# A multi-head attention stage: half-length minimum, work moved to GpSimd and ScalarE, transposes in the score banks

### Which function is being tuned?

```python
# L2: 12 heads of 32, per batch element n = m = 128
q = x @ Wq.T;  k = x @ Wk.T;  v = x @ Wv.T + bv          # 384 -> 384
a = einsum('bnhd,bmhd->bhnm', q, k) * 384**-0.5 + adj[:, None]
pad_mask = all(a == 0, axis=-1)                          # a row of zeros gives zero attention
a = nan_to_num(softmax(where(pad_mask[..., None], -inf, a), axis=-1))
o = einsum('bhnm,bmhd->bnhd', a, v).reshape(B, N, 384)
x = layernorm(x + o @ Wo.T + bo)                         # no gain or shift
```

### What was edited?

All of it is in the multi-head phase.

- The row minimum over 128 scores is replaced. GpSimd adds the two halves of each row (`a_half`), and VectorE takes the minimum of the 64 sums. The maximum is written negated at once, and one minimum and one compare-and-multiply replace three small operations.
- GpSimd also takes over x + bo (`keep_x`). ScalarE takes over the variance and the LayerNorm's output; VectorE has one small new operation for it (`out_shift`).
- x transposed goes from PSUM into `h_hi` on ScalarE directly, and VectorE subtracts from the bank itself, so the copy `h_f` and one cast go. `h_hi` and `h_lo` are double, and so are `y` and `ymv`.
- Normalised probabilities are written in place over the exponentials, not over the scores, and scores are stored in head order.
- Probabilities are transposed into the score banks, x into `rb` bank 1, V into `rb` bank 0.
- The output projection starts when the high part is there and uses the low part last; the first QK product does so with the input's low part.
- The orders in `half` are changed on all engines.

```diff
     return w.rearrange("(c p) n -> p c n", p=P)
-def split_product(pe, out, his, los, rhis, rlos, first=True, close=True, late=None):
+def split_product(pe, out, his, los, rhis, rlos, first=True, close=True, late=None, late_lo=None):
...
         with_rlos.append((hi, rlo))
     early = len(products)
     products += with_rlos
+    if late_lo:
+        late, early = late_lo, 2 * len(his)
+        products = products[0:early:2] + with_rlos + products[1:early:2]
     for i, (a, b) in enumerate(products):
         if late and i == early:
...
     return ra[:, (job + k) % 2, :]
 def e_bank(i):
-    return rb[:, (i if i < 3 else i + 1) % 2, :]
+    return sc[:, i, :]
 def v_bank():
+    return rb[:, 0, :]
+def x_bank():
     return rb[:, 1, :]
...
             heads = slice(HJ * i, HJ * (i + 1))
-            pool.tensor_tensor(a_s[b][:, heads], e_s[b][:, heads],
+            pool.tensor_tensor(e_s[b][:, heads], e_s[b][:, heads],
                                rd[b][:, heads].unsqueeze(2).broadcast_to([P, HJ, S]), ALU.mult).then_inc(p_ready, 1)
+    def halve(b, v):
+        pool.wait_ge(a_ready, R * (GB * v + b + 1))
+        pool.tensor_tensor(a_half[b][:], a_s[b][:, :, 0:S // 2], a_s[b][:, :, S // 2:S],
+                           ALU.add).then_inc(half_ready, 1)
+    def keep_x(it, p, v):
+        pool.wait_ge(x_loaded[p], base + 16 * it + 16)
+        pool.wait_ge(tp_ready, GB * (v + 1))
+        after(pool, wo_taken, GB * (v - 1))
+        pool.tensor_tensor(xres[p][:], xin[p][:], bo_row[:].unsqueeze(1).broadcast_to([P, GB, H]),
+                           ALU.add).then_inc(xin_free[p], 1)
     def out_norm(v):
         pool.wait_ge(yv_ready, v + 1)
+        after(pool, ynm_ready, v)
         pool.tensor_tensor(yr[:], yv[:], mhalf_c[:], ALU.pow).then_inc(yr_ready, 1)
     def half(it, k, has_prev, has_next):
...
             out_norm(v - 2)
         if has_prev:
             normalise(1, v - 1)
+        halve(0, v)
+        keep_x(it, k, v)
+        halve(1, v)
...
-    def open_visit(b, v, k):
+    def open_visit(b, p, v):
         act.wait_ge(tp_ready, GB * v + b + 1)
-        after(act, h_ready, GB * (v - 1) + b + 1)
-        act.activation(h_f[:, :, b, :], a_bank(5 + 2 * b, k)[:, 0:H].rearrange("p (c s) -> p c s", c=KC),
-                       ACT.Copy).then_inc(f_ready, 1)
+        after(act, v_done, GB * (v - 1))
+        act.activation(h_hi[p][:, :, b, :], x_bank()[:, 0:H].rearrange("p (c s) -> p c s", c=KC),
+                       ACT.Copy).then_inc(hh_ready, 1)
...
     def exps(part, b, v):
-        if part == 0:
-            act.wait_ge(nb_ready, GB * v + b + 1)
+        act.wait_ge(nb_ready, GB * v + b + 1)
+        after(act, et_done, 6 * (v - 1) + 3 * b + part + 1)
         for h in range(HJ * part, HJ * (part + 1)):
             act.activation(e_s[b][:, h], a_s[b][:, h], ACT.Exp, bias=nb[b][:, h:h + 1],
                            accum_out=esum[b][:, h:h + 1]).then_inc(e_ready, 1)
+    def out_variance(k, v):
+        act.wait_ge(ymv_ready, GB * (v + 1))
+        after(act, yr_ready, v)
+        act.activation(yv[:].unsqueeze(2), ymv[k][:, :, 1:2], ACT.Copy, bias=1e-5).then_inc(yv_ready, 1)
+    def output(it, p):
+        act.wait_ge(ynm_ready, 2 * it + p + 1)
+        act.wait_ge(stored[p], base + 16 * it + 16)
+        for b in range(GB):
+            i = act.activation(o[p][:, b], y[p][:, b], ACT.Identity, scale=yr[:, b:b + 1], bias=ynm[:, b:b + 1])
+        i.then_inc(o_ready, 1)
     def half(it, k, has_prev, has_next):
         v = n * it + k
         take_qk(0, k, v)
+        if has_prev:
+            exps(0, 1, v - 1)
+            exps(1, 1, v - 1)
         take_qk(1, k, v)
         if has_prev:
-            take_e(0, (0, 1), v - 1)
-            exps(0, 1, v - 1)
+            exps(2, 1, v - 1)
+            take_e(0, (0,), v - 1)
+        if not first(it):
+            out_variance(k, v - 2)
+        if has_prev:
+            take_e(0, (1,), v - 1)
+            take_e(0, (2,), v - 1)
         take_qk(2, k, v)
         if has_prev:
-            take_e(0, (2,), v - 1)
-            exps(1, 1, v - 1)
-            exps(2, 1, v - 1)
             take_o(0, k, v - 1)
-            take_e(1, (0, 1, 2), v - 1)
         if has_next:
-            open_visit(0, v + 1, k)
-        exps(0, 0, v)
-        if has_prev:
+            open_visit(0, 1 - k, v + 1)
+        if not first(it):
+            output(it - 1, k)
+        if has_prev:
+            take_e(1, (0,), v - 1)
+            take_e(1, (1,), v - 1)
+            take_e(1, (2,), v - 1)
             take_o(1, k, v - 1)
         if has_next:
-            open_visit(1, v + 1, k)
+            open_visit(1, 1 - k, v + 1)
+        exps(0, 0, v)
         exps(1, 0, v)
         exps(2, 0, v)
...
-    def open_visit(b, v):
-        dve.wait_ge(f_ready, GB * v + b + 1)
-        dve.tensor_copy(h_hi[:, :, b], h_f[:, :, b]).then_inc(hh_ready, 1)
+    def open_visit(b, p, v):
         dve.wait_ge(hh_ready, GB * v + b + 1)
-        dve.tensor_tensor(h_lo[:, :, b], h_f[:, :, b], h_hi[:, :, b].bitcast(F32), ALU.subtract).then_inc(h_ready, 1)
-    def keep_x(it, p, v):
-        dve.wait_ge(x_loaded[p], base + 16 * it + 16)
-        dve.wait_ge(tp_ready, GB * (v + 1))
-        dve.tensor_tensor(xres[p][:], xin[p][:], bo_row[:].unsqueeze(1).broadcast_to([P, GB, H]),
-                          ALU.add).then_inc(xin_free[p], 1)
+        dve.tensor_tensor(h_lo[p][:, :, b], x_bank()[:, 0:H].rearrange("p (c s) -> p c s", c=KC),
+                          h_hi[p][:, :, b].bitcast(F32), ALU.subtract).then_inc(h_ready, 1)
...
     def scale_scores(it, b, p, v):
         dve.wait_ge(adj_loaded[p], base + 16 * it + 16)
         dve.wait_ge(sc_ready, GB * v + b + 1)
+        after(dve, e_ready, HEADS * (GB * (v - 1) + b + 1))
+        after(dve, half_ready, GB * (v - 1) + b + 1)
         for r in range(R):
-            dve.scalar_tensor_tensor(a_s[b][:, KC * r:KC * (r + 1)], sc[:, r, 0:KC * S].rearrange("p (c s) -> p c s", c=KC),
+            dve.scalar_tensor_tensor(a_s[b][:].rearrange("p (c r) s -> p r c s", r=R)[:, r], sc[:, r, 0:KC * S].rearrange("p (c s) -> p c s", c=KC),
                                      SCALE, adjin[p][:, b].unsqueeze(1).broadcast_to([P, KC, S]),
                                      ALU.mult, ALU.add).then_inc(a_ready, 1)
     def find_max(b, v):
         dve.wait_ge(a_ready, R * (GB * v + b + 1))
-        dve.tensor_reduce(mx[b][:], a_s[b][:], AX_X, ALU.max).then_inc(mx_ready, 1)
-        dve.wait_ge(mx_ready, GB * v + b + 1)
-        dve.tensor_scalar(nb[b][:], mx[b][:], -1.0, None, ALU.mult).then_inc(nb_ready, 1)
+        dve.tensor_reduce(nb[b][:], a_s[b][:], AX_X, ALU.max, negate=True).then_inc(nb_ready, 1)
     def find_pads(b, v):
         u = GB * v + b
-        dve.tensor_reduce(mn[b][:], a_s[b][:], AX_X, ALU.min).then_inc(mn_ready, 1)
+        dve.wait_ge(half_ready, u + 1)
+        dve.tensor_reduce(mn[b][:], a_half[b][:], AX_X, ALU.min).then_inc(mn_ready, 1)
         dve.wait_ge(mn_ready, u + 1)
-        dve.tensor_scalar(zero[b][:], mn[b][:], 0.0, None, ALU.is_equal).then_inc(zero_ready, 1)
-        dve.wait_ge(zero_ready, u + 1)
-        dve.scalar_tensor_tensor(pad[b][:], mx[b][:], 0.0, zero[b][:], ALU.is_equal, ALU.mult).then_inc(pad_ready, 1)
-        dve.wait_ge(pad_ready, u + 1)
-        dve.tensor_scalar(keep[b][:], pad[b][:], -1.0, 1.0, ALU.mult, ALU.add).then_inc(keep_ready, 1)
+        dve.wait_ge(nb_ready, u + 1)
+        dve.tensor_tensor(low[b][:], nb[b][:], mn[b][:], ALU.min).then_inc(low_ready, 1)
     def sums(b, v):
         u = GB * v + b
         dve.wait_ge(e_ready, HEADS * (u + 1))
         dve.reciprocal(rec[:], esum[b][:]).then_inc(rec_ready, 1)
         dve.wait_ge(rec_ready, u + 1)
-        dve.wait_ge(keep_ready, u + 1)
-        dve.tensor_tensor(rd[b][:], rec[:], keep[b][:], ALU.mult).then_inc(rd_ready, 1)
+        dve.wait_ge(low_ready, u + 1)
+        dve.scalar_tensor_tensor(rd[b][:], low[b][:], 0.0, rec[:], ALU.is_lt, ALU.mult).then_inc(rd_ready, 1)
...
     def add_x(it, b, p, k, v):
         u = GB * v + b
         dve.wait_ge(wo_done, u + 1)
         dve.wait_ge(xin_free[p], it + 1)
-        dve.tensor_tensor(y[:, b], a_bank(4 + 4 * b, k)[:, 0:H], xres[p][:, b], ALU.add).then_inc(wo_taken, 1)
-    def out_stats(b, v):
+        after(dve, o_ready, 2 * it + p - 1)
+        dve.tensor_tensor(y[p][:, b], a_bank(4 + 2 * b, k)[:, 0:H], xres[p][:, b], ALU.add).then_inc(wo_taken, 1)
+    def out_stats(b, p, v):
         u = GB * v + b
         dve.wait_ge(wo_taken, u + 1)
-        dve.bn_stats(ystats[:, b], y[:, b]).then_inc(yst_ready, 1)
+        dve.bn_stats(ystats[:, b], y[p][:, b]).then_inc(yst_ready, 1)
         dve.wait_ge(yst_ready, u + 1)
         dve.sem_inc(dve_gate, 1)
-        dve.bn_aggr(ymv[:, b], ystats[:, b]).then_inc(ymv_ready, 1)
-    def variance(v):
-        dve.wait_ge(ymv_ready, GB * (v + 1))
-        dve.tensor_scalar(yv[:].unsqueeze(2), ymv[:, :, 1:2], 1e-5, None, ALU.add).then_inc(yv_ready, 1)
```

(223 more changed lines are left out.)

18 lines of the change are left out of this document (8 added, 10 removed).

### What did one profiled run look like?

How to read it: one execution, slowest core, us unless ns; L and a number is a source line. 1 busy time by engine, 2 the same in 40 slices (tenths; PEclk the granted TensorE clock), 3 DMA queues, 4 the chain that set the end, 5 groups by cost and what they waited for, 6 DMA issues and landing times. The chain is left out here.

```text
span 3118.8 us, 66783 instructions
## 1 busy us (share of the span) xinstructions
PE 2948.3 (95%) x22144; PEld 2867.8 (92%) x22144; DVE 2425.6 (78%) x5618; ACT 1843.3 (59%) x4851; POOL 1295.2 (42%) x1346
## 2 busy tenths in 40 slices
PE   8999999999969999999999996999999996999997
PEld 8999999999969999999999996888888885999997
DVE  6877778788775667666666666999999997788887
ACT  4444444444435666666666664777777775667676
POOL 1324233232323445445445442333333332667675
PEclk9999999999989999999999998999999998999999
DMA  3110111101011100110110110211111111122221
GB/s 129 33 47 29 43 38 40 39 29 52 29 47 46 42 29 24 39 32 24 35 34 25 35 34 28 71 35 47 37 45 37 45 41 39 51 66 63 64 66 54
DMA packets 123289, 135.84 MB, mean 44 GB/s; under 512 B 8015, under 2 KB 123227, under 8 KB 123229
## 3 DMA queue, kind: packets, MB, share of 16 engines
q1 hardware_dynamic: 123228, 135.07, 13.8%
HBM read 80.51 MB, written 54.53 MB: 43 GB/s over the span
## 5 line engine op out<-in xcount | busy, mean ns | idle before, releaser
L147 PE MATMUL g_pj<-g_w_hi,g_h_hi 128*128 128x384 f32 x2112 | 720.0, 341 | 4.4 <-DVE g_v_lo L1154 4.4
L147 PE MATMUL g_pj<-g_w_hi,g_h_lo 128*128 128x384 f32 x2112 | 712.6, 337 | 0.0
L147 PE MATMUL g_pj<-g_w_lo,g_h_hi 128*128 128x384 f32 x2112 | 484.2, 337 | 0.0
L147 PEld LDWEIGHTS g_pj<-g_w_hi,g_h_hi 128*128 128x128 f32 x2112 | 399.2, 189 | 8.3 <-DVE g_v_lo L1154 8.3
L147 PEld LDWEIGHTS g_pj<-g_w_hi,g_h_lo 128*128 128x128 f32 x2112 | 398.6, 189 | 0.0
L147 PEld LDWEIGHTS g_pj<-g_w_lo,g_h_hi 128*128 128x128 f32 x2112 | 379.0, 188 | 0.0
L1513 POOL TENSOR_TENSOR mh_a_s<-mh_e_s,mh_rd 128x512 f32<-128x512 f32 x192 | 194.4, 1041 | 421.4 <-DVE mh_rd L1663 421.4
L1154 DVE TENSOR_TENSOR g_v_lo<-g_pj,g_v_hi 128x384 fp32r<-128x384 f32 x384 | 209.4, 553 | 168.1 <-ACT g_v_hi L1003 166.7
L1571 ACT ACTIVATE mh_e_s<-mh_a_s,mh_nb 128x128 f32<-128x128 f32 x768 | 297.3, 396 | 7.9 <-DVE mh_nb L1645 7.9
L147 PE MATMUL g_pj<-g_h_hi,g_w_hi 128*128 128x256 f32 x1152 | 289.7, 281 | 2.4 <-DVE g_h_hi L484 2.4
L147 PE MATMUL g_pj<-g_h_hi,g_w_lo 128*128 128x256 f32 x1152 | 289.2, 281 | 0.0
(11 more groups left out here) (200 smaller groups left out, 8382.6 us busy)
## 6 DMA issues: line engine op xcount, KB each, us to landing
x<-o SPq DMA_DIRECT2D x96, 384.0 KB, 2.7
xin<-x SPq DMA_DIRECT2D x96, 384.0 KB, 3.5
xin<-in_x SPq DMA_DIRECT2D x32, 384.0 KB, 3.6
out_x<-o SPq DMA_DIRECT2D x32, 384.0 KB, 2.8
adjin<-in_adj SPq DMA_DIRECT2D x64, 128.0 KB, 3.2
adjin<-adj_t SPq DMA_DIRECT2D x64, 128.0 KB, 3.2
adj_t<-g_adj_t SPq DMA_DIRECT2D x32, 128.0 KB, 2.7
raw<-in_L_gnn_W_left SPq DMA_DIRECT2D x3, 576.0 KB, 4.5
```

What stands on the lines that cost most here:

```text
L147: last = pe.matmul(out, a, b, start=(first and i == 0), stop=(close and i == len(products) - 1))
```

### How fast was the old version?

| | before |
|---|---|
| median of three runs | 3120.92 us |
| time of the profiled execution | 3120.46 us |
| its span | 3118.8 us |
| TensorE busy over the span | 2948.3 us (95%) |
| VectorE | 2425.6 us (78%) |
| ScalarE | 1843.3 us (59%) |
| GpSimd | 1295.2 us (42%) |
| granted TensorE clock, mean | 0.983 |

### What happened to the run time?

Run time went down by 1.6%.

The changed kernel took 3070.82 us (median of 4 runs, 3069.96 to 3072.53) beside 3120.86 us for the kernel before (median of 4 runs): a ratio of 0.9838, interval 0.9827 to 0.985, so 50 us less. Its profiled execution took 3072.53 us, with a span of 3070.8 us.

A forecast was written before the change was run, and what follows sets the result against it. TensorE's work was taken to bound a visit at 20.6 us against about 22.0: at most 45 us over 32 visits, less 10 us of waits for ScalarE, gives 35 us gain and 3086 us, range 3066 to 3108.

The forecast's parts named there:

- VectorE and TensorE are nearly full, TensorE's work does not shrink, so the gain is its idle time: Multi-head phase: VectorE works 94.20 us of 100, TensorE 93.66; with the same matmuls and transposes, only TensorE's idle time is gained.
- With VectorE free, TensorE's wait for the low part vanishes: Output projection: TensorE's wait of 1.5 us per visit for the low part should vanish once VectorE loses 5.5 us of work.
- Six matmuls ahead of the low part help to hide the wait: Output projection: six matmuls placed before the low part's use, with VectorE free, should remove the 1.5 us wait per visit.
- A ceiling of 20.6 us a visit, a gain of at most 45 us: Multi-head phase: TensorE's 20.6 us a visit is the ceiling, against about 22.0 before; 1.4 x 32 = 45 us.
- About 0.3 us a visit, 10 us, come back as waits for ScalarE: Short TensorE waits between probability transposes, copy of the third QK bank and scores: about 0.3 us a visit, 10 us.
- The strongest way to the other side: ScalarE's fixed order makes TensorE wait 2 us a visit: Exponentials at a half's end, outputs ahead of second-element copies: TensorE waits 2 us per visit, near 3135 us; chance slower 0.09.
- VectorE's and the others' load: Work per visit: VectorE falls from 20.7 to about 15 us, ScalarE rises from 15.7 to 17, GpSimd from 7.3 to 12 or 13.

### Why was the prediction right, and where it was not?

**The result.** Predicted were 3086 us with a range of 3066 to 3108; measured were 3070.82. The direction and the range held. The gain was 50 us where 35 were forecast.

**Main cause of the measured outcome.** In the multi-head phase TensorE waited 1.5 us in each visit (41.4 us in 27 visits) ahead of the first output projection. In the kernel before, ScalarE took eight exponentials (3.1 us) ahead of the copy of the high part, from which VectorE makes the low part that this projection waited for. The changed order takes them earlier, in ScalarE's idle time during the QK projections: its waits for the QK products fell from 75.8 to 23.1 us in 560. With only four of the exponentials put back in front of that copy the changed kernel took 3123.41 us: all of the gain was gone, while VectorE worked only 75 us in 100.

The new order needs the row maxima earlier. In the old kernel, with four exponentials moved forward and nothing else, ScalarE waited 3.2 us a visit for the maximum and the kernel took 3163.1 us; with VectorE relieved as well (half of the row minimum left out, x + bo on GpSimd) that wait was as long, and it took 3161.92 us. With VectorE's old work put back into the changed kernel, ScalarE waited for no maximum and the kernel took 3090.21 us. So 31 of the 50 us came with the new orders and banks under an almost full VectorE, and 19 us more with the relief. What TensorE's own new order and banks give of the 31 us was not run alone.

**VectorE and TensorE are nearly full, TensorE's work does not shrink, so the gain is its idle time.** Right. TensorE went from 93.66 to 99.50 us busy in 100 at a granted clock of 1.00 on both sides, and it now sets the visit.

**With VectorE free, TensorE's wait for the low part vanishes.** It vanished, but this was the wrong reason, and it is the step that failed in its mechanism. The prediction took the engine named in the wait (VectorE, which writes the low part) together with its 94% for the cause. In the old order, cutting VectorE's row minimum to a quarter took 2.4 us a visit from it. The kernel took 3115.01 us, 7 us less, and the wait stayed 1.54 us. The timeline of before shows the reason: ScalarE had no gap for 7 us ahead of the high part, and VectorE idled 0.33 us for the last exponential. The Trainium skill, page "Perfetto Trace Analysis", section "Identifying the Most-Contended Engine", advises to optimize the engine of highest occupancy first. Here, relief alone of an engine at 94% was worth 7 us.

**Six matmuls ahead of the low part help to hide the wait.** Hardly needed. With the low part demanded up front again the kernel took 3074.16 us, at most 3 us more. In the changed kernel the low part is ready at 2222.2 us and the projection begins at 2222.33.

**A ceiling of 20.6 us a visit, a gain of at most 45 us.** Close: the visit fell from 21.9 to 20.45 us by the spacing of the residual adds, 45.5 us over the phase. TensorE's busy time per visit, which was taken as the floor, fell itself from 20.5 to 20.35 us, about 5 us in 32 visits. Part of it is that the busy time of before holds longer matmuls behind each wait: the projection's high-part products averaged 372 ns before and 353 ns after. The start of the phase gave 2.8 us more, where hardly any change was forecast.

**About 0.3 us a visit, 10 us, come back as waits for ScalarE.** This is the term that was mis-sized most. No wait of a matmul is left in the list of after. The waits that the prediction named are there, 30.5 us in 560, but on the weight loads of the attention products, 0.2 to 0.3 us each, and TensorE idles only 0.5 us in 100, or 0.1 us a visit. Of the 15 us by which the gain was larger than forecast, this is about 6; the lower floor and the start of the phase are most of the rest.

**The strongest way to the other side: ScalarE's fixed order makes TensorE wait 2 us a visit.** It didn't happen, but it named the sensitive place: four exponentials in another slot cost 1.6 us a visit.

**VectorE's and the others' load.** Forecast were 15, 17 and 12 to 13 us a visit for VectorE, ScalarE and GpSimd. By the busy shares over a visit of 20.5 us they were 16.5, 17.0 and 12.5. VectorE is above because its small operations saved nothing where 1.0 us was forecast: those that went took 1.6 us a visit (nine at 0.17), and of the three that came the new shift of 128x2 took 989 ns and two minima of 128x12 took 298 ns each.

### What carries over to other kernels?

Before putting a wait down to the engine that ends it, follow the timeline back through that engine's own waits to the engine that had no gap: here the low part came from VectorE, but ScalarE's queue of exponentials held it. In an in-order queue, work with slack goes behind the copy that the bounding engine starts from, or well ahead of it; here four exponentials in the wrong slot cost as much as the whole change gave. Relief of a full engine paid little in an order that could not use it: 2.4 us a visit less work gave 7 us in the old order, and 3.5 us a visit less gave 19 us in the new one.

### What did the runs show of the hardware?

VectorE and GpSimd hold each other up. VectorE's small shift operation (two inputs of 128x2 in SBUF) averaged 989 ns, while the small product mh_rd of 128x12 took 171 ns. The shift starts at 2220.40 us, just after GpSimd began its normalisation of 128x512 at 2220.34. With the LayerNorm outputs put back on VectorE beside GpSimd's normalisation they averaged 1161 ns each; in the kernel before, where GpSimd was then idle, 477 ns. It also goes the other way: GpSimd's power function took 701 ns on average in the changed kernel, and 1411 ns before, when VectorE's addition x + bo ran beside it (1.37 us from 2195.39, the addition from 2195.25). The Trainium skill, page "SBUF — State Buffer", section "Who interferes with whom", says that a VectorE instruction with two SBUF inputs, or in a two-port mode, contends with GpSimd's reads, and that in a two-port mode the later one blocks until the first is done. The trace agrees, for the two-input shift as well: 989 ns is about the length of one of GpSimd's products (1043 ns).

GpSimd's addition x + bo over 768 columns took 1829 ns; the same addition took 959 ns on VectorE in the kernel before.
